# Memory coefficients by three masked products, query work spread over the steps, and idle products moved

### What does this kernel compute?

```python
def step(carry, x_t):
    params, mom = carry
    k = _l2norm(x_t @ Wk)
    v = x_t @ Wv
    lr = MAX_LR * jnp.mean(jax.nn.sigmoid(x_t @ w_lr), axis=1)
    forget = jnp.mean(jax.nn.sigmoid(x_t @ w_forget), axis=1)
    eta = jnp.mean(jax.nn.sigmoid(x_t @ w_eta), axis=1)
    g = grad_fn(params, k, v)          # of mean((mlp(params, k) - v) ** 2)
    new_mom = eta * mom - lr * g       # per image, for each matrix
    new_params = params * (1.0 - forget) + new_mom
...
q = _l2norm(jnp.einsum('btcd,de->btce', x, Wq))
(paramsT, momT), _ = jax.lax.scan(step, (params0, mom0), jnp.swapaxes(x, 0, 1))
final = jax.tree.map(lambda p: jnp.mean(p, axis=0), paramsT)
return _mlp(final, q)                  # the query is first needed here
```

### Which lines change?

- Coefficients: VectorE multiplies `vals` by a table of zeros and ones into `gate_vals` (6 rows x 7 x 64). Three products with 6 rows, of 256, 128 and 64 columns, write all coefficients into bank 6; before, ten products wrote them into bank 1. The learning rate is picked out by a mask and a sum on VectorE.
- Query: the projection is two separate products into banks 0 and 1, one ahead of the loop and one right behind the first hidden sum. ScalarE squares and copies each half apart. The eight square sums, before in one block of step 0, are one in each of steps 1 to 8, into free columns of bank 5; their lower bound is taken in step 9, the power -0.5 by GpSimd in four parts in steps 10 to 13, and the spreading in step 14.
- Keys: the second half's keys of steps 1 to 15 are made behind the first `arg` of step 0 instead of ahead of it.
- Idle products: step 0 gets one behind the first half of the key squares, two behind the coefficients, one before and one behind the Gram product, and three ahead of `w_turned`; ahead of the loop five more stand around the first group norm, and five between the key squares and the loop are left out, as is the one at the start of step 0. The one of each step from 1 on is taken out.

```diff
...
@@ -48,7 +48,8 @@
 def _const_layout():
     at = 0
     for name, width in (("ident", P), ("pair_half", P), ("sum16", P), ("ones64", P), ("dup64", P),
-                        ("same_pair", P), ("center", C), ("center_t", P), ("half_sel", 2 * P), ("tok_sel", J * P), ("gate_scale", 2),
+                        ("same_pair", P), ("center", C), ("center_t", P), ("half_rows", P), ("tok_rows", P), ("one_rows", P),
+                        ("gate_rows", 7), ("own_pair", J), ("gate_scale", 2),
                         ("eps", 1), ("head_sum", 2 * 32)):
         CONST_COLS[name] = (at, at + width)
         at += width
...
@@ -369,10 +372,11 @@
                     kept_hidden(0, "w20_new")
                 kept_channels(qe[:, 1, :], w11, "w11_new", t + 1)
                 kept_hidden(2, "w21_new")
-                if t == 0:
-                    pool.wait_ge(sem("half_set"), 1)
+                if 10 <= t < 14:
+                    part = slice(4 * (t - 10), 4 * (t - 9))
+                    pool.wait_ge(sem("pool_set"), POOL_SET["half"])
                     pool.wait_ge(sem("q_squares"), 1)
-                    pool.tensor_tensor(q_inv[:, :], q_inv[:, :], minus_half[:, :], ALU.pow).then_inc(sem("q_inv"), 1)
+                    pool.tensor_tensor(q_inv[:, part], q_inv[:, part], minus_half[:, part], ALU.pow).then_inc(sem("q_inv"), 1)
 
             def separators(buf, length):
                 pool.memset(buf[:, :].rearrange("p (n s) -> p n s", s=length + 1)[:, :, 0], 0.0).then_inc(sem("pool_set"), 1)
@@ -464,7 +468,7 @@
                 act.activation(v_neg[:, :].rearrange("p (t j g w) -> p g t j w", t=NS, j=J, g=BH)[64 * b2:64 * b2 + 64, b2],
                                psf[64 * b2:64 * b2 + 64, 6 * BANK:8 * BANK].rearrange("p (j t w) -> p t j w", j=J, t=NS),
                                ACT.Copy, scale=-1.0).then_inc(sem("v_ready"), 1)
-            act.wait_ge(sem("kbd_first"), 1)
+            act.wait_ge(sem("kbd_ready"), 2)
             act.wait_ge(sem("h_cleared"), 1)
             act.activation(ps[:, 5, 0:P], k_all[:, 0:P], ACT.Copy).then_inc(sem("k_seed"), 1)
             for t in range(NS):
@@ -488,22 +492,26 @@
                     act.wait_ge(sem(done), t + 1)
                     act.activation(out, ps[:, bank, col:col + P], ACT.Copy).then_inc(sem(ready), 1)
 
+                def query(n):
+                    act.wait_ge(sem("kq_done"), n + 2)
+                    act.activation(sq[:, n, :], ps[:, n, :], ACT.Square).then_inc(sem("kq_sq"), 1)
+                    act.activation(qraw[:, n * BANK:(n + 1) * BANK], ps[:, n, :], ACT.Copy).then_inc(sem("qraw"), 1)
+
                 hidden(0, "z0_done", "u0_ready", "z0_sq")
                 evicted(h1bd[:, :], 5, 0, "h1_ps", "h1_ready")
                 if t:
                     turned(6, 0, "w20_tp", "w20_d", -0.5)
-                else:
-                    act.wait_ge(sem("kq_done"), 2)
-                    act.activation(sq[:, :, :], ps[:, 2:4, :], ACT.Square).then_inc(sem("kq_sq"), 1)
                 hidden(1, "z1_done", "u1_ready", "z1_sq")
                 if t:
                     turned(7, 2, "w21_tp", "w21_d", -0.5)
                 else:
-                    act.activation(qraw[:, :], psf[:, 2 * BANK:4 * BANK], ACT.Copy).then_inc(sem("qraw"), 1)
+                    query(0)
                 evicted(rbd[:, :], 5, 0, "h2_ps", "r_ready")
                 tanh(1, th1, "y1", "tanh1")
                 if t:
                     turned(6, 1, "w11_tp", "w11_e")
+                else:
+                    query(1)
                 tanh(0, z_t0[:, 0, :], "y0", "tanh0")
 
                 act.wait_ge(sem("lr_tp"), t + 1)
@@ -699,38 +707,40 @@
 
             dve.wait_ge(sem("gate_sig"), 1)
             link(dve.tensor_reduce(gsum[:, :], gates[:, :].rearrange("p (n w) -> p n w", w=W), AX_X, ALU.add))
-            dve.tensor_scalar(vals[:, :], gsum[:, :], cst("gate_scale", 6)[:, 0:1], cst("gate_scale", 6)[:, 1:2], ALU.mult, ALU.add)\
-               .then_inc(sem("vals"), 1)
+            link(dve.tensor_scalar(vals[:, :], gsum[:, :], cst("gate_scale", 6)[:, 0:1], cst("gate_scale", 6)[:, 1:2], ALU.mult, ALU.add))
 
             dve.wait_ge(sem("kq_norm"), 1)
             link(dve.tensor_scalar(k_inv[:, :], k_inv[:, :], 1e-12, None, ALU.max))
             link(dve.reciprocal(k_inv[:, :], k_inv[:, :]))
             dve.tensor_copy(nrm[:, :].rearrange("p (n c) -> p n c", c=C),
                             k_inv[:, :].unsqueeze(2).broadcast_to([P, 2 * J * BH, C])).then_inc(sem("k_spread"), 1)
+            dve.tensor_tensor(gate_vals[:, :, :], vals[:, :].unsqueeze(1).broadcast_to([6, 7, J * NS]),
+                              cst("gate_rows", 6).unsqueeze(2).broadcast_to([6, 7, J * NS]), ALU.mult).then_inc(sem("vals"), 1)
 
             dve.wait_ge(sem("pool_set"), POOL_SET["bd"])
             dve.wait_ge(sem("kraw"), 1)
             dve.wait_ge(sem("inv_tp"), 1)
-            def keys(first, end):
-                for b2 in range(BH):
-                    s = slice(64 * b2, 64 * b2 + 64)
-                    last = dve.tensor_tensor(kbd[:, :].rearrange("p (t j g w) -> p g t j w", t=NS, j=J, g=BH)[s, b2, first:end],
-                                             kraw[s, :].rearrange("p (j t w) -> p t j w", j=J, t=NS)[:, first:end],
-                                             psf[s, 2 * BANK:4 * BANK].rearrange("p (j t w) -> p t j w", j=J, t=NS)[:, first:end], ALU.mult)
-                return last
-
-            keys(0, 1).then_inc(sem("kbd_first"), 1)
-            keys(1, NS).then_inc(sem("kbd_ready"), 1)
+            def keys(b2, first, end):
+                s = slice(64 * b2, 64 * b2 + 64)
+                return dve.tensor_tensor(kbd[:, :].rearrange("p (t j g w) -> p g t j w", t=NS, j=J, g=BH)[s, b2, first:end],
+                                         kraw[s, :].rearrange("p (j t w) -> p t j w", j=J, t=NS)[:, first:end],
+                                         psf[s, 2 * BANK:4 * BANK].rearrange("p (j t w) -> p t j w", j=J, t=NS)[:, first:end], ALU.mult)
+
+            for b2 in range(BH):
+                keys(b2, 0, 1).then_inc(sem("kbd_ready"), 1)
+            keys(0, 1, NS).then_inc(sem("kbd_ready"), 1)
 
             def coefficients():
                 dve.wait_ge(sem("coef_ps"), 1)
                 for i, buf in ((0, eta_e), (1, keep_e)):
                     dve.tensor_copy(buf[:, :].rearrange("p (t j g) -> p g j t", t=NS, j=J),
-                                    ps[:, 1, 128 * i:128 * i + 128].rearrange("p (g j t) -> p g j t", g=BH, j=J))
+                                    ps[:, 6, 128 * i:128 * i + 128].rearrange("p (g j t) -> p g j t", g=BH, j=J))
                 for i, buf in ((0, eta_d), (1, keep_d)):
                     dve.tensor_copy(buf[:, :].rearrange("p (t j) -> p j t", t=NS),
-                                    ps[:, 1, 256 + 64 * i:320 + 64 * i].rearrange("p (j t) -> p j t", j=J))
-                dve.tensor_copy(lrn[:, :], ps[:, 1, 384:384 + NS]).then_inc(sem("coef_ready"), 1)
+                                    ps[:, 6, 256 + 64 * i:320 + 64 * i].rearrange("p (j t) -> p j t", j=J))
+                link(dve.tensor_tensor(lr_pairs[:, :, :], ps[:, 6, 384:384 + J * NS].rearrange("p (j t) -> p j t", j=J),
+                                       cst("own_pair").unsqueeze(2).broadcast_to([P, J, NS]), ALU.mult))
+                dve.tensor_reduce(lrn[:, :], lr_pairs[:, :, :].rearrange("p j t -> p t j"), AX_X, ALU.add).then_inc(sem("coef_ready"), 1)
                 dve.wait_ge(sem("coef_ready"), 1)
 
             def updated(m, new, grad, count):
@@ -773,7 +783,9 @@
                     updated(0, "w20_new", "g20", t)
                     updated(1, "w11_new", "g11", t)
                 arg(0, "z0_sq", "y0")
-                if t:
+                if t == 0:
+                    keys(1, 1, NS).then_inc(sem("kbd_ready"), 1)
+                else:
                     updated(2, "w21_new", "g21", t)
 
                 dve.wait_ge(sem("h1_ready"), t + 1)
@@ -793,6 +805,9 @@
                 dve.wait_ge(sem("factor1"), t + 1)
                 dve.wait_ge(sem("tanh1"), t + 1)
                 dve.scalar_tensor_tensor(z_p[:, 1, :], th1, -1.0, z_g[:, 1, :], ALU.add, ALU.mult).then_inc(sem("slope1"), 1)
+                if t == 9:
+                    dve.wait_ge(sem("kq_sum"), 1 + 2 * J)
+                    dve.tensor_scalar(q_inv[:, :], ps[:, 5, 2 * P:2 * P + 2 * J * BH], 1e-24, None, ALU.max).then_inc(sem("q_squares"), 1)
 
                 dve.wait_ge(sem("slope1"), t + 1)
                 dve.wait_ge(sem("du1_done"), t + 1)
@@ -805,16 +820,13 @@
                         dve.tensor_tensor(by_pair(br10[:, :]), momentum(3), by_pair(q10), ALU.add).then_inc(sem("br10"), 1)
                     mom_scale(1)
                     mom_scale(2)
-                else:
-                    dve.wait_ge(sem("kq_sum"), 2)
```

(115 more changed lines are left out.)

### What did one profiled run look like?

One profiled execution on the slowest core, in us unless ns is written; L12 is line 12 of the kernel. 1 busy time (PEld: TensorE's weight loads), 2 busy tenths in 40 slices (PEclk: granted clock), 3 DMA queues, 4 the chain that ended last, 5 costly groups with the idle time before them and its releaser, 6 DMA issues.

```text
span 341.9 us, 7875 instructions
## 1 busy us (share of the span) xinstructions
PE 291.3 (85%) x3219; PEld 195.5 (57%) x3241; DVE 230.6 (67%) x432; ACT 147.5 (43%) x335; POOL 165.2 (48%) x232
## 2 busy tenths in 40 slices
PE   8699699799999999999999999979857768786563
PEld 3243357577777787777777777743335634224122
DVE  0914635124587778887787777765696998599964
ACT  2002481414355656555555565424126521985002
POOL 9800001555367788777777777600000662487501
PEclk9989996655699999999999999999999889969569
DMA  8100000000000000000000000000000000000001
GB/s 307 74 0 0 2 0 1 2 2 1 2 3 2 4 3 2 2 2 3 4 4 2 4 2 2 3 0 0 2 2 0 0 2 0 1 0 0 0 1 63
DMA packets 900, 4.29 MB, mean 13 GB/s; under 512 B 96, under 2 KB 96, under 8 KB 864
## 3 DMA queue, kind: packets, MB, share of 16 engines
q1 hardware_dynamic: 864, 3.78, 2.9%
HBM read 3.26 MB, written 0.52 MB: 11 GB/s over the span
## 4 chain that ended last, share of the span: by engine, by line
PE 64%; DVE 27%; issue 4%; ACT 4%; POOL 0%; DVEq 0%; ACTq 0%; POOLq 0%
PE ps L1121 15%; PE ps L1116 9%; PE ps L1131 7%; PE ps L1107 6%; PE ps L1005 4%; PE ps L1040 3%; PE ps L1092 3%; DVE arena_mem L740 3%; DVE rb L951 2%; PE ps L1057 2%; PE ps L1213 2%; DVE arena_att L866 2%; DVE arena_att L937 2%; PE ps L1265 1%; PE ps L1051 1%
## 5 line engine op out<-in xcount | busy, mean ns | idle before, releaser
L344 POOL TENSOR_SCALAR z_e<-z_sq 128x128 f32<-128x128 f32 x32 | 9.5, 298 | 75.1 <-ACT z_sq L475 74.0
L980 PE MATMUL ps<-zero 128*128 128x512 bf16 x128 | 34.8, 423 | 4.7 <-DVE uf L886 2.7
L740 DVE TENSOR_TENSOR arena_mem<-ps,arena_mem 128x512 f32<-128x512 f32 x48 | 31.5, 685 | 8.7 <-PE ps L1131 8.7
L484 ACT ACTIVATE arena_mem<-ps 128x512 f32<-128x512 f32 x45 | 26.9, 598 | 16.7 <-PE ps L1121 14.9
L330 POOL TENSOR_TENSOR arena_mem<-arena_mem,keep_e 128x512 f32<-128x512 f32 x32 | 33.4, 1042 | 0.0
L338 POOL TENSOR_TENSOR arena_mem<-arena_mem,keep_d 128x512 f32<-128x512 f32 x32 | 33.3, 1040 | 0.0
L1121 PE MATMUL ps<-const_sb,arena_mem 128*128 128x128 f32 x180 | 30.9, 296 | 0.0
L980 PEld LDWEIGHTS ps<-zero 128*128 128x128 bf16 x134 | 13.5, 108 | 25.3 <-issue 10.7
L1116 PE MATMUL ps<-act_u,arena_mem 128*64 128x16 f32 x512 | 21.4, 215 | 5.3 <-DVE arena_mem L740 3.3
L1116 PEld LDWEIGHTS ps<-act_u,arena_mem 128*64 128x64 f32 x512 | 18.7, 142 | 11.6 <-issue 11.6
L1131 PE MATMUL ps<-arena_mem 32*128 32x128 f32 x512 | 24.7, 312 | 0.0
(11 more groups left out here) (270 smaller groups left out, 685.6 us busy)
## 6 DMA issues: line engine op xcount, KB each, us to landing
param_sb<-param SPq DMA_DIRECT2D x1, 1001.5 KB, 8.7
const_sb<-const SPq DMA_DIRECT2D x1, 897.5 KB, 5.3
arena_conv<-band SPq DMA_DIRECT2D x1, 768.0 KB, 6.7
xs_sb<-xs SPq DMA_DIRECT2D x1, 512.0 KB, 3.5
out<-xh SPq DMA_DIRECT2D x2, 256.0 KB, 2.1
```

What stands on the lines that cost most here:

```text
L484: act.activation(we[:, 1, :] if m == 1 else wd[:, m, :], ps[:, bank, :], ACT.Copy, scale=scale).then_inc(sem(cp), 1)
L740: dve.tensor_tensor(by_pair(w11 if m == 1 else we[:, m, :]), momentum(m), by_pair(qe[:, m, :]), ALU.add)\
L980: pe.matmul(ps[:, bank, :], zero_bf[:, 0:P], zero_bf[:, :], start=True, stop=True)
```

### How long did it take before?

| | before |
|---|---|
| time, median of 3 runs (lowest to highest) | 343.35 us (341.7 to 343.85) |
| the profiled execution's own time | 343.77 us |
| its span in the profile | 341.9 us |
| mean granted TensorE clock over the span | 0.904 |
| TensorE busy (PE) | 291.3 us, 85% |
| VectorE busy (DVE) | 230.6 us, 67% |
| GpSimd busy (POOL) | 165.2 us, 48% |
| ScalarE busy (ACT) | 147.5 us, 43% |
| chain that ended last | PE 64%, DVE 27%, issue 4%, ACT 4% |

### Faster or slower?

New time over old: 0.947, so faster.

| | before | after |
|---|---|---|
| time, median (lowest to highest) | 342.74 us, 4 runs (341.7 to 343.85) | 324.57 us, 4 runs (323.74 to 325.61) |
| ratio, 95% interval | | 0.947 (0.942 to 0.952) |
| span of the profiled execution | 341.9 us | 322.0 us |
| mean granted TensorE clock | 0.904 | 0.956 |
| TensorE busy (PE) | 291.3 us | 276.3 us |

The account below looks back on a forecast made before the run. The prediction took the kernel, where the change acts, to be bound by TensorE and its clock. Its terms, 343.35 - 11 - 6.6 - 0.5 + 1.6, gave 326.9 us, stated as 327.5, range 323.5 to 340 us.

Parts of the forecast that it names:

- the loop is bound by TensorE, and there by its clock: Steps 0 and 1 and their approach: clock granted at 5 to 6 tenths; step 1 takes 15.84 us, against 9.23 at 1.00.
- the clock would hold: Step 0 and step 1: idle products filling some 1.7 us of gaps hold the clock at 1.00; total 326.9 us.
- The forecast for the clock falling: Step 0: if the clock still falls, only moved work is won, part paid back by half-rate idle products; about 340 us.
- Step 0 was forecast: Step 0, from 23.0 us: a full-rate step of 9.23 plus query copies and first coefficients, about 12 us; 11 us won.
- step 1 was forecast: Step 1, 15.84 us at the lower clock and 9.23 at 1.00: gives 6.6 us if the clock holds.
- step 2 was forecast: Step 2: gives about 0.5 us if the clock holds.
- The square sums were forecast: Steps 1 to 8: the query's square sums come back on the path, about 0.2 us in each, 1.6 us lost.
- taking out the later steps' idle product: Later steps: gives nothing, as the next product is released by VectorE's weight update, 0.23 us after TensorE went idle.
- its way to a slower kernel: Later steps without their idle product drop to the lower clock, 6.6 us each; four give 353 us; slower by over 1%: 0.10.
- The sum, 326.9 us: Whole kernel: 343.35 - 11 - 6.6 - 0.5 + 1.6 = 326.9 us, stated as 327.5 us.

Follow-up runs that it names:

- the experiment with the old width: Changed kernel with the coefficients by ten narrow products and constants of 897 KB as before, against the changed kernel: 325.62, 324.98, 325.92 and 368.89 us.

### Why was the prediction right?

The main cause of the gain is TensorE's clock. Before, it was granted at 0.50 from 54.2 to 61.1 us and from 64.5 to 91.8 us, in most of step 0 and all of step 1; after, at 1.00 through the whole loop. Step 0 fell from 23.00 to 10.84 us and step 1 from 15.84 to 9.35 us, 18.7 of the 19.9 us between the two spans. Step 1's 6.5 us are clock alone: the same step took 9.23 us at 1.00 before, and its new square sum costs about 0.1. Step 0's 12.2 us are clock and moved work together: at the full clock ten narrow coefficient products cost 1.36 us more than three wide ones, and the block of square sums 1.84 us, as measured, and the projection is 1 to 2 us, an estimate: half of its 3.30 us at the low clock, or the 2.80 us that putting it back added to step 0, less up to half of the 3.4 us that the clock was then down. So some 7 to 8 us, an estimate from these, are clock. The busy time of the kernel before in stretches of one us (span, PE, PEld, DVE, ACT, POOL, granted clock, DMA), where its clock fell and rose, and below it TensorE's rows ahead of the second fall, with the idle time before each in brackets:

```profile
54.00:55.00 1.00, 1.00 (x9) 0.97 (x8) 0.48 (x2) 0.28 (x1) 0.09 (x1) 0.62 0.00 0
...
61.00:62.00 1.00, 0.52 (x1) 0.00 (x0) 0.00 (x0) 0.45 (x1) 0.00 (x0) 0.97 0.00 0
...
64.00:65.00 1.00, 0.85 (x17) 0.82 (x18) 0.29 (x1) 0.39 (x3) 1.00 (x2) 0.74 0.00 0
...
91.00:92.00 1.00, 0.71 (x6) 0.44 (x7) 1.00 (x4) 0.45 (x2) 0.23 (x1) 0.61 0.00 0
```

```profile
62.89 0.65 PE L1116 MATMUL ps<-act_u,arena_mem 128*64 128x16 f32 x16 [1.37 <-ACT act_u L474]
64.15 0.83 PE L1107 MATMUL ps<-rbd,arena_mem 128*64 128x32 f32 x16 [0.61 <-ACT rbd L489]
```

- That the loop is bound by TensorE, and there by its clock, was right. Step 1 has nearly the same instructions before and after (one square sum more), and went from 15.84 us at 0.50 to 9.35 us at 1.00. The Trainium skill ("TensorE: Matmul & The Clock Gate", section "Part 1: The HAM clock gate") says that the array runs at 1.2 or 2.4 GHz by how busy it has lately been. The two levels agree with the traces, 0.50 and 1.00.
- That the clock would hold was put as the likeliest case, and it did: at 1.00 through the loop of the profiled execution, and the other three took about as long (323.74 to 325.61 us in all four). What holds it was named only as the idle products, seven products of a zero tile, 128 x 512, that the change puts into step 0. (The one behind the first half of the key squares stands ahead of the loop; it stayed in every experiment on the changed kernel.) They are needed: with the seven taken out the kernel took 344.9 to 345.6 us in three executions and 328.5 in a fourth. They are not enough: put into the kernel before alone they gave 336.2 us, most of it by step 1 (9.85 us and not 15.84), with the clock down from 54.4 to 61.2 us and again from 68 us, behind the block of square sums. It takes the moved query work too. With the projection alone put back behind the Gram product (that of the step's keys with the next step's) the clock was down for 3.4 us, step 0 took 13.64 us instead of 10.84, and the kernel 329.2 us instead of 324.6; 1.8 us of that difference lie near the end of the kernel, by its profile, in a dip that the move does not explain. Whether the projection holds the clock as wide work or by closing the gaps of 0.60 and 0.47 us around the first hidden sum is not shown. For the square sums there is only the second fall behind their block; no run puts them back alone. Of the idle products the three in the widest gap, in which ScalarE copies the query and the residual, did nothing that could be measured: without them the kernel took 324.55 us.
- The forecast for the clock falling, that only the moved work is won (340 us), was too mild. Without the idle products three whole steps behind step 0 ran at the low clock, where the kernel before had one, and the time was 345 us: the moved work was won and lost again.
- Step 0 was forecast at about 12 us and took 10.84; step 1 was forecast to give 6.6 us and gave 6.49; step 2 was forecast to give about 0.5 and gave 0.17.
- The square sums were forecast to give back 1.6 us in steps 1 to 8, sized from the 3.41 us that the block took at half clock. This term was too large: a step with one takes 9.34 to 9.35 us against 9.23 without, 0.9 us in all eight. At full clock the product with two columns shows as a row of 0.28 us, but adds only about 0.12 to the step.
- That taking out the later steps' idle product gives nothing was right. With it put back the kernel took 323.87 us, and the next product starts 0.94 us after the hidden sum either way, as it waits for VectorE's weight update. Nor did a later step of the loop fall to the low clock without it, which the prediction had as its way to a slower kernel: all ran at 1.00.
- Missed altogether: the loop starts 2.05 us earlier (51.56 to 49.51 us). About 0.3 us lie between the convolution and the loop, where four idle products used to delay the turning of the key norms. It began 0.64 us after its input was ready, and now begins 0.15 us after. The other 1.7 us lie in the convolution, which took 12.24 us with the clock down for a while and 10.54 with it at 1.00. The dip is not what the change took away: all five experiments that are built on the changed kernel show it (12.23 or 12.24 us). They started the convolution earlier, though, at 13.9 to 14.9 us against 15.7, and ended it at 26.2 to 27.1 us against 27.9. The only part of the change that acts there is the narrower table of constants; the experiment with the old width ended it at 27.1 us, and so did one with the new. Where this came from is open.
- Missed as well, and small: steps 2 and 10 take 9.63 and 9.58 us, against 9.35 and 9.22 of their neighbours. In step 10 VectorE starts an operation (`dz`) 0.46 us after its last one, against 0.22 us in each of steps 1 to 8, and TensorE waits 0.32 us for the result. In step 2 GpSimd stands still for 0.48 us ahead of a product that TensorE waits for. The trace does not say why. It is not the query's lower bound, which VectorE takes in step 9: that step took 9.22 us. The rows of step 10, VectorE's and TensorE's:

```profile
150.62 0.29 DVE L814 SCALAR_TENSOR_TENSOR dz<-z_p,ps 128x128 f32<-128x128 f32 x1 [0.46 <-PE ps L1116]
```

```profile
151.06 0.65 PE L1125 MATMUL ps<-dz,arena_mem 128*64 128x16 f32 x16 [0.32 <-DVE dz L814]
```

- The coefficients in three products are worth little by themselves. With the ten narrow products kept and the rest of the change in place the kernel took 325.6 us in three executions, and step 0 12.20 us instead of 10.84. The fourth took 368.9 us at a mean clock of 0.803. What set it off is open, since it was not the profiled one.

The sum, 326.9 us, came out 2.3 us above the measured 324.57 us: step 0 was sized 1.2 us too long, the square sums 0.7 too dear, and the 2.05 us ahead of the loop were not foreseen, while steps 2 and 10 together came out some 0.7 longer than forecast, the medians differ by less than the profiled pair that these figures are from (18.2 against 19.9 us), and the sum started from a time before of 343.35 us, 0.6 above the measured 342.74. So the terms partly cancel, and that the total came so close is partly luck. The products between the idle ones, on the other hand, got no credit for holding the clock, which made no number wrong but left out a part of the cause.

### What carries over to other kernels?

When a stage of many dependent small products is slow, read the granted clock of each stretch beside its busy time before counting instructions: here a step took 15.8 us at one level and 9.3 us at the other with nearly the same instructions, while no piece of the moved work was worth over 2 us at the full clock. In this case it paid to place wide work that was due anyway (the projection) in the gaps of the stage, to spread narrow work (the sums of two columns) thinly over steps that run at full clock, and to close what was left with idle products. Test such a repair over several executions and piece by piece, as each piece alone may do little, and the clock can still fall in some executions only.

### What did the runs show of the hardware?

- The clock fell without an idle gap of note: in the kernel before at 54.2 us, with no gap over 0.4 us in the 10 us ahead of it (the widest from 49 us on was 0.38 us). The same page of the Trainium skill (section "HAM oscillation — how this bites in real kernels") warns of idle gaps. At this fall there was none of the kind it describes; from 51.6 us on TensorE had done products of 16 to 64 columns, some with only 6 rows. The second fall of the same kernel, at 64.5 us, did come behind idle time, of 1.37 and 0.61 us.
- A TensorE that the profile shows as busy does not by that get its clock back. Without the seven idle products it was busy for 47.1 of 47.2 us (three steps) at 0.50, and rose in the fourth. In the kernel before, in the same with the idle products, and in the changed one with its projection put late, it rose within the products of 512 columns (61.1, 61.2 and 56.8 us). The later rises, at 91.8, 74.6 and, without the seven, 111.1 us, came 0.9 to 1.4 us into a step of the loop.
- At the lower level a step of 9.2 to 9.4 us takes 6.4 to 6.6 us more, and how long it lasts seems to differ between executions of one program: one took 328.5 or 345 us at a mean clock of 0.925 or 0.875, another 325 or 369 us at 0.952 or 0.803.
